# Products of K and V over tokens: sixteen 128-column matmuls split into 32-column ones, head by head

## Chip, cores and metric

The kernel runs on one core of a Trainium2 chip. The metric is the device time of one execution in microseconds (us); lower is better. The number given for the kernel before is the median of three runs.

## What is computed

The input x has 2048 tokens of 512 features. It is normalised per token to xn, and two branches use it:

```python
q = xn @ Wqk + bqk;  k = q
v = silu(xn @ Wv + bv);  u = silu(xn @ Wu + bu)
q, kh, vh = elu(heads(q)), elu(heads(k)), heads(v)       # 16 heads of 32 features
kv  = einsum('bhnd,bhne->bhde', kh, vh)                  # one 32 x 32 block per head
out = einsum('bhnd,bhde->bhne', q, kv)                   # heads joined again: 2048 x 512
s   = (u * (layernorm(out) * ln_g + ln_b)) @ Wo + bo
g   = silu(ffn(xn))                                      # gated, 2048 hidden features
result = x + s * g
```

The change concerns `kv` alone: for each of the 16 heads the sum over all tokens of the outer product of a 32-vector of k and a 32-vector of v.

## The kernel before

All arithmetic runs on one core. Tokens come in four tiles of 512 (`TILE`, counted by t), two tiles to a pass p. Inside a pass the projections (K, U, and the gate and up halves of the feed-forward branch) are run as groups (`run_group`) of seven block products each (Strassen's scheme), and every product is made from three fp32r matmuls of a high and a low part (`product`, lines 1159 to 1161). A group is 42 matmuls with 512 streamed columns. Sync (SP) loads the raw weights, ScalarE (ACT) and GpSimd (POOL) split them into the two parts ahead of their group, and VectorE (DVE) combines the products from the PSUM banks. Every engine has its program written out by hand, in order; engines meet only at semaphores.

K is needed with tokens on the partitions for the sum over tokens. `transpose_k(t)` (line 1251) turns the four 128-token blocks of a tile by TensorE into PSUM banks 4 to 7, and ACT copies them to `knat_home(t)` (`k_nats`, line 684). V has been made in that layout (`v_home(t)`). `accumulate_kv(t)` (line 1255) then waits for both copies and multiplies: m counts four groups of 128 features (four heads each), b counts the four 128-token blocks, and each step is a plain fp32 matmul of 128 tokens x 128 features of K (the loaded weights) by 128 tokens x 128 features of V (streamed), added up over b in a 128 x 128 piece of the bank `kv_bank(t)` (4 or 5). Only the four 32 x 32 blocks on the diagonal of each piece belong to `kv`; the others are products of one head's K with another head's V. `kv_add(t)` (line 973) on DVE takes the diagonal blocks out of the bank with four additions of 32 partitions each into `kvblk` (line 980) and counts `kv_added`. The off-diagonal part of `kvblk` is zero from a memset at the start, and `attend` (line 1299) uses it as a block-diagonal 128 x 128 matrix in pass 1.

TensorE's order in a pass around the change is: the three groups K0, K1 and U0, `transpose_k(2p)`, group U1, `accumulate_kv(2p)`, `transpose_k(2p + 1)`, the group `gate(p, 0)`, `accumulate_kv(2p + 1)`, the group `up(p, 0)`. So `accumulate_kv` runs four times. Behind the first call of a pass the transposes follow without a wait, except that the one into the bank that holds the sums (b = 3) waits for `kv_added`; the second call is followed by a group. On DVE the addition of `kv_add(2p)` stands between the last blocks of the group U1 and the first sum of the group `gate(p, 0)`.

Of the kernel before, what the change touches and what calls it, by code (L numbers as in the profile page):

```python
# [12 lines left out]
P = 128  # L13
# [3 lines left out]
DH = 32  # L17
# [15 lines left out]
def build(nc, x, xT, w_in, w_down, w_v, w_o, bqk, bu, bo, ln_g, ln_b, bv, outT):  # L33
    N, D = x.shape
    NT = N // TILE
    NB = TILE // P
# [10 lines left out]
    with ctx:  # L47
# [47 lines left out]
        bank = [ctx.enter_context(nc.psum_tensor(f"bank{b}", [P, TILE], F32)) for b in range(8)]  # L95
# [91 lines left out]
        def v_home(t):  # L187
            return half_of(f if t < 2 else ra, t % 2)

        def knat_home(t):  # L190
            return half_of(ra if t < 2 else f, t % 2)

        def half_of(region, j):
            return region[:, 4 * j:4 * j + 4, :]
# [73 lines left out]
        def kv_bank(t):  # L268
            return 4 + t % 2
# [886 lines left out]
        def _(pe):  # L1156
# [98 lines left out]
            def accumulate_kv(t):  # L1255
                pe.wait_ge(knat_done, NB * (t + 1))
                pe.wait_ge(v_done, NB * (t + 1))
                for m in range(NK):
                    for b in range(NB):
                        last = pe.matmul(bank[kv_bank(t)][:, m * P:(m + 1) * P],  # L1260
                                         knat_home(t)[:, b, m * P:(m + 1) * P],
                                         v_home(t)[:, b, m * P:(m + 1) * P], start=b == 0, stop=b == NB - 1)
                last.then_inc(kv_ready, 1)

            def project_down(C):
# [74 lines left out]
            for p in range(2):  # L1340
                for i in (2 * p, 2 * p + 1):
                    for b in range(NB):
                        if i == 0 and b == NB - 1:
                            transpose_x(1)
                        project_v(i, b)
                if p == 1:
                    project_down(NCP - 1)
                run_group(group(p, K0))
                run_group(group(p, K0 + 1))
                run_group(group(p, U0))  # L1350
                transpose_k(2 * p)
                run_group(group(p, U0 + 1))
                accumulate_kv(2 * p)
                transpose_k(2 * p + 1)
                run_group(gate(p, 0))
                accumulate_kv(2 * p + 1)
                run_group(up(p, 0))
                for c in range(1, NCP):
                    C = NCP * p + c
                    run_group(gate(p, c))  # L1360
                    project_down(C - 1)
                    if p == 0 and c in (4, 6):
                        transpose_x(c // 2)
                    if p == 1 and c % 2 == 1:
                        attend(c // 2, C - 1)
                    if p == 1 and c % 2 == 0:
                        transpose_z(c // 2 - 1, C - 1)
                    run_group(up(p, c))
# [49 lines left out]
```

## Time and profile before

| what | value |
|---|---|
| median of 3 runs | 727.95 us (726.69 to 728.01) |
| profiled execution, time | 727.36 us |
| profiled execution, span | 725.4 us |
| instructions | 9415 |
| PE (TensorE matmul) busy | 97% of the span |
| DVE, ACT, POOL busy | 62%, 44%, 55% |
| HBM traffic | 100 GB/s over the span |

The profile is one execution on the chip. PE is TensorE's matmuls, PEld its weight loads (LDWEIGHTS), which overlap PE; DVE is VectorE, ACT ScalarE, POOL GpSimd, SP SyncE. "Idle" in brackets is the time an engine stood still before an instruction, with the releaser behind an arrow. Records of matmuls overlap, since matmuls are pipelined: the distance from start to start is what each adds, and the recorded duration is longer than that. The chain of work that ended last is followed back from the last instruction, and its rows give what each stretch adds to the end. Shapes are partitions x elements; "128\*128 128x512" is the weights' shape ahead of the streamed operand's. Line numbers are those of the kernel before.

### The profile page before, as it was taken

The numbers are of one execution on the slowest core, as the hardware profiler recorded it, in microseconds if no ns is written. First come the engines' busy times: TensorE is split into PE (matmuls) and PEld (weight loads), VectorE is DVE, ScalarE is ACT, GpSimd is POOL, SyncE is SP. The second block draws the span as 40 slices with busy tenths as digits, with TensorE's granted clock in tenths as the row PEclk, the third lists the DMA queues.
The fourth block names the chain that finished last, engine by engine and source line by source line (L and its number), as shares of the span: only waits on it lengthen the run. The fifth ranks groups of instructions, "written<-read, shape, count | busy, mean of one in ns | idle before, by whom it ended". The sixth has DMA issues, their size and how long they took to land.

```text
span 725.4 us, 9415 instructions
## 1 busy us (share of the span) xinstructions
PE 706.7 (97%) x3338; PEld 590.7 (81%) x3338; DVE 449.5 (62%) x692; ACT 319.1 (44%) x560; POOL 400.3 (55%) x397
## 2 busy tenths in 40 slices
PE   6999999999999999999999999999999999999997
PEld 6887888888888888877888888788878887888786
DVE  6577236656665584678554365856576666758864
ACT  4669545244262445435487543244143413433340
POOL 4659696365654665546558567445745456334341
PEclk9999999999999999999999999999999999999999
DMA  6104521411211010203046340107101510432683
GB/s 211 65 29 160 180 87 39 154 51 60 79 37 59 30 59 30 88 0 102 29 146 233 117 174 29 59 30 250 69 30 48 214 59 30 145 116 93 253 294 116
DMA packets 21901, 73.49 MB, mean 101 GB/s; under 512 B 2784, under 2 KB 2784, under 8 KB 18912
## 3 DMA queue, kind: packets, MB, share of 16 engines
q1 hardware_dynamic: 21856, 72.89, 28.7%
q8 instruction: 28, 0.46, 0.3%
q14 instruction: 17, 0.14, 0.1%
HBM read 55.06 MB, written 17.83 MB: 100 GB/s over the span
## 4 chain that ended last, share of the span: by engine, by line
PE 83%; DVE 9%; ACT 3%; POOL 2%; issue 2%; DMA 1%; SPq 0%; DVEq 0%; POOLq 0%; ACTq 0%
PE bank L1159 26%; PE bank L1161 26%; PE bank L1160 26%; PE bank L1299 2%; PE bank L1260 2%; POOL wop_lo L455 1%; DVE rb L833 1%; PE bank L1251 1%; PE bank L1308 1%; DMA f<-in_x 1%; DVE f L883 1%; DVE xb_lo L1066 1%; DVE xb_lo L851 1%; DVE hb L992 1%; DVE hb L935 1%
## 5 line engine op out<-in xcount | busy, mean ns | idle before, releaser
L444 POOL TENSOR_TENSOR wop_lo<-raw,wop_hi 128x512 fp32r<-128x512 f32 x80 | 83.0, 1038 | 150.3 <-ACT wop_hi L541 145.8
L1159 PE MATMUL bank<-xt_hi,wop_hi 128*128 128x512 f32 x352 | 137.4, 390 | 5.4 <-DVE u L918 5.4
L1161 PE MATMUL bank<-xt_hi,wop_lo 128*128 128x512 f32 x352 | 137.0, 389 | 0.0
L1160 PE MATMUL bank<-xt_lo,wop_hi 128*128 128x512 f32 x352 | 137.0, 389 | 0.0
L1051 DVE TENSOR_TENSOR f<-f,bank 128x512 f32<-128x512 f32 x112 | 76.9, 687 | 72.2 <-PE bank L1161 72.2
L1159 PE MATMUL bank<-xb_hi,wop_hi 128*128 128x512 f32 x272 | 107.5, 395 | 1.9 <-DVE hb L935 1.4
L1161 PE MATMUL bank<-xb_hi,wop_lo 128*128 128x512 f32 x272 | 105.9, 389 | 0.0
L1160 PE MATMUL bank<-xb_lo,wop_hi 128*128 128x512 f32 x272 | 105.9, 389 | 0.0
L444 POOL TENSOR_TENSOR wop_lo<-wsum,wop_hi 128x512 fp32r<-128x512 f32 x80 | 101.7, 1293 | 0.0
L1161 PE MATMUL bank<-h_hi,wd_lo 128*128 128x512 f32 x256 | 99.6, 389 | 0.0
L1159 PE MATMUL bank<-h_hi,wd_hi 128*128 128x512 f32 x256 | 99.6, 389 | 0.0
L1160 PE MATMUL bank<-h_lo,wd_hi 128*128 128x512 f32 x256 | 99.6, 389 | 0.0
L705 ACT ACTIVATE h_hi<-hb 128x512 fp32r<-128x512 f32 x64 | 38.9, 632 | 120.5 <-DVE hb L992 120.5
L1159 PEld LDWEIGHTS bank<-xt_hi,wop_hi 128*128 128x128 f32 x352 | 66.1, 188 | 20.7 <-DVE u L918 7.0
L461 POOL TENSOR_TENSOR wd_lo<-raw_down,wd_hi 128x512 fp32r<-128x512 f32 x32 | 41.4, 1316 | 74.5 <-ACT wd_hi L574 74.5
L1161 PEld LDWEIGHTS bank<-xt_hi,wop_lo 128*128 128x128 f32 x352 | 66.1, 188 | 13.8
L1160 PEld LDWEIGHTS bank<-xt_lo,wop_hi 128*128 128x128 f32 x352 | 66.1, 188 | 13.5
L935 DVE TENSOR_TENSOR g<-bank,u 128x512 f32<-128x512 f32 x54 | 37.3, 692 | 50.0 <-PE bank L1161 49.9
L1159 PEld LDWEIGHTS bank<-xb_hi,wop_hi 128*128 128x128 f32 x272 | 51.1, 188 | 12.9 <-DVE hb L935 1.9
L1161 PEld LDWEIGHTS bank<-xb_hi,wop_lo 128*128 128x128 f32 x272 | 51.1, 188 | 10.7
L1160 PEld LDWEIGHTS bank<-xb_lo,wop_hi 128*128 128x128 f32 x272 | 51.1, 188 | 10.0
L1160 PEld LDWEIGHTS bank<-h_lo,wd_hi 128*128 128x128 f32 x256 | 48.1, 188 | 10.0
(118 smaller groups left out, 1173.0 us busy)
## 6 DMA issues: line engine op xcount, KB each, us to landing
raw<-in_w_in SPq DMA_DIRECT2D x40, 512.0 KB, 3.6
raw_down<-in_w_down SPq DMA_DIRECT2D x16, 512.0 KB, 3.4
q_dram<-rb SPq DMA_DIRECT2D x4, 1024.0 KB, 4.9
ra<-q_dram SPq DMA_DIRECT2D x4, 1024.0 KB, 7.2
ra<-u_dram SPq DMA_DIRECT2D x4, 1024.0 KB, 5.0
y_dram<-ra SPq DMA_DIRECT2D x3, 1024.0 KB, 9.1
f<-in_x SPq DMA_DIRECT2D x8, 256.0 KB, 6.1
raw<-in_w_v SPq DMA_DIRECT2D x4, 512.0 KB, 5.3
```

The lines of the kernel that those rows point to most:

```text
L444: pool.tensor_tensor(wop(wop_lo, gamma, op, ops), src, f32(wop(wop_hi, gamma, op, ops)), ALU.subtract)\
L455: pool.tensor_tensor(wv_of(wop_lo, p, k, part), raw_v(p, k)[:, part], f32(wv_of(wop_hi, p, k, part)), ALU.subtract).then_inc(w_split, 1)
L461: pool.tensor_tensor(wd_lo[:, u, :], raw_down[:, u, :], f32(wd_hi[:, u, :]), ALU.subtract)\
L705: act.activation(h_hi[:, i, :], hb[:, i, :], ACT.Copy).then_inc(h_rounded, 1)
L833: dve.tensor_scalar(dst[:, b, :], source(b), mean[:, b:b + 1], rstd[:, b:b + 1], ALU.subtract, ALU.mult).then_inc(z_normal, 1)
L935: return dve.tensor_tensor(dst, bank[psum][:, :], u[:, :], ALU.add)
L1051: dve.tensor_tensor(f[:, n, :], f[:, n, :], source, ALU.add).then_inc(f_added, 1)
L1159: pe.matmul(out, w[0], a[0], start=first, stop=False, skip_group_check=onto)
L1160: pe.matmul(out, w[0], a[1], start=False, stop=False, skip_group_check=onto)
L1161: return pe.matmul(out, w[1], a[0], start=False, stop=last, skip_group_check=onto)
L1260: last = pe.matmul(bank[kv_bank(t)][:, m * P:(m + 1) * P], knat_home(t)[:, b, m * P:(m + 1) * P], v_home(t)[:, b, m * P:(m + 1) * P], star ...
L1299: last = pe.matmul(bank[4 + b][:, m * P:(m + 1) * P], half_of(ra, 0)[:, m, b * P:(b + 1) * P], kvblk[:, m, :], start=True, stop=True)
```

## The change

Each matmul of `accumulate_kv` is replaced by four, one per head. Each takes the 32 columns of K of one head as weights and the 32 columns of V of the same head as streamed operand, with all 128 tokens on the partitions, and writes a 32 x 32 block: output partitions 32j to 32j + 31, and the head's own 32 columns in the bank. These are just the blocks that `kv_add` reads; the others are no longer computed. The waits ahead, the order over m and b, the accumulation over b, and the one signal behind the last matmul stay as they are. No other engine's program changes.

```diff
@@ -1257,9 +1257,11 @@
                 pe.wait_ge(v_done, NB * (t + 1))
                 for m in range(NK):
                     for b in range(NB):
-                        last = pe.matmul(bank[kv_bank(t)][:, m * P:(m + 1) * P],
-                                         knat_home(t)[:, b, m * P:(m + 1) * P],
-                                         v_home(t)[:, b, m * P:(m + 1) * P], start=b == 0, stop=b == NB - 1)
+                        for j in range(P // DH):
+
+                            head = slice(m * P + j * DH, m * P + (j + 1) * DH)
+                            last = pe.matmul(bank[kv_bank(t)][j * DH:(j + 1) * DH, head], knat_home(t)[:, b, head],
+                                             v_home(t)[:, b, head], start=b == 0, stop=b == NB - 1)
                 last.then_inc(kv_ready, 1)
```

P is 128, DH is 32, NK and NB are 4.

## Rows read from the trace of the kernel before

**Rows 1.** The page: PE's busy time, granted clock in 40 slices, chain by engine.
```profile
PE 706.7 (97%) x3338; PEld 590.7 (81%) x3338; DVE 449.5 (62%) x692; ACT 319.1 (44%) x560; POOL 400.3 (55%) x397
...
PEclk9999999999999999999999999999999999999999
...
PE 83%; DVE 9%; ACT 3%; POOL 2%; issue 2%; DMA 1%; SPq 0%; DVEq 0%; POOLq 0%; ACTq 0%
```

**Rows 2.** Waits of PE over the span: total us, times, longest us.
```profile
PE bank L1159 <- DVE u L918: 5.4, 4, 1.4
PE bank L1177 <- DVE f L883: 3.9, 3, 2.4
...
PE bank L1159 <- DVE hb L935: 1.4, 1, 1.4
PE bank L1159 <- POOL wop_lo L455: 1.2, 1, 1.2
```

**Rows 3.** The changed line (L1260): durations in ns, then first and last start.
```profile
L1260 PEld LDWEIGHTS bank<-f,ra x64: 187/192/192, 83.7 to 102.3; 128*128 128x128 f32 x64
L1260 PE MATMUL bank<-f,ra x64: 270/275/275, 83.9 to 102.4; 128*128 128x128 f32 x64
L1260 PEld LDWEIGHTS bank<-ra,f x64: 187/192/192, 400.8 to 419.4; 128*128 128x128 f32 x64
L1260 PE MATMUL bank<-ra,f x64: 270/275/275, 401.0 to 419.5; 128*128 128x128 f32 x64
```

**Rows 4.** Timeline of PE around the second call, 97 to 103.3 us: start, length.
```profile
98.52 0.39 PE L1160 MATMUL bank<-xb_lo,wop_hi 128*128 128x512 f32 x1
98.74 0.39 PE L1161 MATMUL bank<-xb_hi,wop_lo 128*128 128x512 f32 x1
98.97 3.73 PE L1260 MATMUL bank<-f,ra 128*128 128x128 f32 x32
102.46 0.48 PE L1159 MATMUL bank<-xb_hi,wop_hi 128*128 128x512 f32 x1
102.77 0.40 PE L1160 MATMUL bank<-xb_lo,wop_hi 128*128 128x512 f32 x1
103.01 0.39 PE L1161 MATMUL bank<-xb_hi,wop_lo 128*128 128x512 f32 x1
```

**Rows 5.** Timeline of all engines just before the first call, 83 to 84.3 us.
```profile
83.26 0.39 PE L1159 MATMUL bank<-xb_hi,wop_hi 128*128 128x512 f32 x1
83.26 0.19 PEld L1160 LDWEIGHTS bank<-xb_lo,wop_hi 128*128 128x128 f32 x1
...
83.48 0.39 PE L1160 MATMUL bank<-xb_lo,wop_hi 128*128 128x512 f32 x1
83.49 0.19 PEld L1161 LDWEIGHTS bank<-xb_hi,wop_lo 128*128 128x128 f32 x1
```

**Rows 6.** The same timeline behind the first call, 87.3 to 90 us.
```profile
87.51 2.09 PE L1251 MATMUL bank<-ident,rb 128*128 128x128 f32 x16
87.71 1.18 DVE L980 TENSOR_TENSOR kvblk<-kvblk,bank 32x128 f32<-32x128 f32 x4 [2.88 <-PE bank L1260]
...
88.94 0.42 PEld L1251 LDWEIGHTS bank<-ident,rb 128*128 128x128 f32 x4 [0.20 <-DVE kvblk L980]
```

**Rows 7.** The chain that ended last, 70 to 110 us: start, us added.
```profile
84.10 3.57 PE bank L1260 x32
...
99.13 3.57 PE bank L1260 x32
```

**Rows 8.** Busy time by engine in windows: first call, group between, second call.
```profile
core 0: us, PE busy (x) PEld busy (x) DVE busy (x) ACT busy (x) POOL busy (x), PEclk, DMA share, GB/s
83.90:87.50 3.60, 3.60 (x33) 3.56 (x33) 0.69 (x1) 1.05 (x2) 0.94 (x2) 1.00 0.28 104
89.40:98.90 9.50, 9.50 (x44) 7.89 (x43) 2.77 (x4) 5.83 (x12) 6.70 (x6) 1.00 0.29 91
98.90:102.50 3.60, 3.60 (x35) 3.56 (x33) 0.69 (x1) 2.36 (x5) 3.52 (x6) 1.00 0.63 208
```

**Rows 9.** The page's DMA queues: packets, MB, share of 16 engines' span.
```profile
q8 instruction: 28, 0.46, 0.3%
```

## Prediction

> **What bounds the kernel now.** I read the page first, then PE's waits, the rows of the changed line, and last the timeline and the chain around it. The page has PE busy for 706.7 of 725.4 us, at full granted clock in every slice, and most of the chain is PE's [rows 1]. The waits show how little slack PE has: the longest sum is 5.4 us in four pieces, and a few others of 1 to 4 us [rows 2]. None lies next to the changed line: in the stretch from 97 to 103 us PE's matmuls start one behind the other without a gap [rows 4], and in the windows around the first two calls PE is busy for the whole of each [rows 8]. So what the changed line takes is on the path, and a microsecond there is a microsecond of the result, unless something else comes late. TensorE's granted clock there is 1.00, the upper of its two levels, 2.4 GHz [rows 8].
>
> The line runs in four calls, two near 84 and 99 us and two near 401 and 416 us [rows 3]. A call has 16 matmuls in the program and 32 records in the trace: each fp32 matmul is recorded as two pairs of weight load and matmul. The chain gives each of the four calls 3.57 us, of which two rows stand here [rows 7], so 3.57 / 32 = 0.1116 us from one pair to the next. The recorded 275 ns [rows 3] is the length of one pipelined record, not the spacing, and must not be multiplied. All four calls together take 4 x 3.57 = 14.3 us, 2% of the span. That is all that the change touches.
>
> **What the change does, part by part.** Per call 16 matmuls become 64, so 32 pairs become 128, if each is split in two as now: 96 more, 384 over four calls. Each loads 32 columns of weights in place of 128 and streams 32 in place of 128. The streamed columns in a call stay as many (16 x 128 = 64 x 32). Three quarters of the products fall away, since the blocks off the diagonal were never read, but a matmul's time here does not follow its products; it follows what is streamed and loaded. So the whole question is the spacing of a 32-column pair.
>
> Price of a pair. The trace has two shapes. A 512-column matmul on fp32r operands follows its predecessor after about 0.227 us (98.52 to 98.74, 102.77 to 103.01, 83.26 to 83.48) [rows 4, 5]; the 128-column fp32 pair takes 0.1116 us, about half, so it acts as if it streamed 256 columns, each column twice. In proportion to columns a 32-column pair is then 111.6 / 4 = 27.9 ns. But if one column goes in per cycle at 2.4 GHz, 512 columns are 213.3 ns and 256 are 106.7, so the spacings hold 13.5 and 4.9 ns more, which may belong to the instruction and not to its columns. Then a 32-column pair, 64 column passes, is 26.7 + 4.9 = 31.6 ns with the surplus of the same operation, and 40.2 ns with that of the other. I take 31.6, as the row it comes from is the very line that is changed. A call is then 128 x 31.6 = 4.04 us, 0.47 us more than now, and four calls 1.9 us more. The ends: 128 x 27.9 = 3.57 us, nothing gained or lost, and 128 x 40.2 = 5.15 us, 6.3 us more in four calls. A gain is not excluded; it is the first rival.
>
> Weight loads. They cost nothing now: the load for the next matmul starts when the one before begins to stream (83.26 and 83.26, 83.48 and 83.49) [rows 5], on PEld beside PE. PEld shows busy for 3.56 of 3.60 us in the call [rows 8], but its records of 192 ns [rows 3] come every 112 ns and overlap each other, so this tells that a load takes at most the spacing of a pair, not how much less. At 32 columns load and stream shrink alike, and the cover stays if both shrink in proportion. If it goes, that is the second rival.
>
> Switching. PE goes from full-width work to 32-column pieces and back, eight times. The trace shows no such switch. The nearest row, from fp32 pairs to fp32r matmuls at the end of the second call, costs nothing: from 98.97 to the second matmul behind the call (102.77) are 3.80 us, which is 3.57 + 0.227 [rows 4]. The other end is that PE lets its results drain first: 275 - 112 = 163 ns each. I take the middle, 0.08 us, since the nearest row changes the operand and not the width; eight are 0.65 us, between 0 and 1.3. The Trainium skill (TensorEngine Tiling, Key Properties) says that a change of tiling mode drains TensorE; by that alone the eight would stand at the upper end, 1.3 us, as an estimate. No row here shows it.
>
> The rest. The two waits ahead of each call and the one signal behind it stay, and no queue and no DMA is moved. VectorE's four additions into kvblk wait for the call's last matmul and start behind it (87.71); the next transposes start at once, and only their last four wait 0.20 us for these additions [rows 6]. Both move with the end of the call, so this wait neither grows nor goes. SP, POOL and ACT feed later groups and only gain time if the call is longer. If it is shorter, POOL has room: 6.70 us busy in the 9.50 us of the group between the calls [rows 8]. The 768 added PE instructions come over the instruction queue, which moved 0.46 MB for 9415 instructions at 0.3% of the engines [rows 9]: some 40 KB more, hidden by an idle queue.
>
> Sum: 1.9 + 0.65 = 2.55 us more. The profiled execution took 727.36 us (span 725.4 and 2.0 around it), so 729.9 us on its scale; the median of the runs, 727.95, is 0.6 us above it, and on that scale I say **730.5 us**, 0.35% slower. About 0.2% (1.5 us) is what a measurement of this kernel can tell from no change, so this is just outside.
>
> **The rivals.**
>
> Heads run beside each other (faster). The four pieces write four different strips of 32 partitions, so they could occupy four strips of the array at a time. The place is inside the call; it decides as soon as a head's first pair starts before the last pair of the head before it has streamed. The two pairs of one head add into the same place and still follow each other. With one of the two hidden behind the neighbour, a call is 64 steps of 31.6 ns = 2.02 us, 1.55 less than now; four calls give -6.2 + 0.65 = -5.5 us: 722.4 us. Against it: in the trace every matmul waits for the spacing of the one before, even where the output bank changes [rows 4]; but all those use the full width, so the rows cannot exclude it. The Trainium skill (TensorEngine Tiling, Key Properties) states that different tiles run loads and matmuls in parallel; by that the gain is there, and no row of this case bears it out so far.
>
> Loads no longer hidden (slower). If at 32 columns load and matmul come one after the other, a pair is 2 x 27.9 = 55.8 ns, a call 7.14 us, and four calls cost 14.3 + 0.65 = 14.9 us: 742.9 us. For it speaks that a quarter of the time per pair leaves a quarter of the room for anything fixed, and that a load's record now is longer (192 ns) than the spacing [rows 3]; against it that load and stream start within 10 ns of each other [rows 5]. A rule beside it, from the Trainium skill (TensorE: Matmul & The Clock Gate, Back-to-back issue gap): 1 to 64 columns cost about 60 cycles whatever their number. Counted once per pass, that estimate makes a pair some 50 ns, near this rival; counted once per pair, it changes nothing. No run here shows either.
>
> The change does not do what it says: a piece costs as much as a full matmul. Then 384 more pairs at 111.6 ns are 42.9 us, with the switches 43.5: 771.5 us. Against it: spacing halves from 512 to 128 columns [rows 4, 7], so columns do count.
>
> **How the numbers follow.** Forecast 0.50, heads side by side 0.24, loads exposed 0.21, full price 0.05. The likeliest case alone spans 728.0 (both lower ends) to 735.5 (6.3 + 1.3). The range 722.4 to 743.0 takes in the two nearer rivals at their prices; left out are the last rival, overlap that is better than one in two, and pairs dearer than 56 ns. Faster by over 0.2%: 0.22 of the first rival and 0.01 of the forecast, 0.23. Within 0.2%: 0.13 of the forecast (pairs under some 30 ns, cheap switches) and 0.02 of a weak overlap, 0.15. Slower: the rest, 0.36 + 0.21 + 0.05 = 0.62.
>
> **What would show it.** In the changed trace the line should have 512 matmul records of 32 columns, and the chain or the timeline a call of about 4.1 us: right between 3.6 and 5.2, overlap below 3, exposed loads near 7, full price at 14. The start of the first full-width matmul behind a call shows the switch. PE's waits should be the same as before; a new wait on DVE kvblk or on POOL behind a call would mean that something hidden has come out. The prediction is wrong if the call's length is right and the total differs by more than 1.5 us from it, or if the pair's spacing is outside 27.9 to 40.2 ns.

## The result and the profile after

The changed kernel takes 718.57 us in the median of six runs against 727.32 us for the kernel before in six: ratio 0.9882, 95% interval 0.9867 to 0.9896, so 1.0% to 1.3% faster. The forecast was 730.5 us and slower, the range 722.4 to 743.0; both are wrong. The profiled execution took 719.32 us, with a span of 717.3 us.

The page of the changed kernel, the lines that answer to [rows 1] and [rows 9]:

```profile
PE 698.0 (97%) x3722; PEld 580.7 (81%) x3722; DVE 450.6 (63%) x692; ACT 319.0 (44%) x560; POOL 401.8 (56%) x397
...
PEclk8999999999999999999999999999999999999999
...
q8 instruction: 31, 0.51, 0.3%
```

PE is as full as before and has 384 records more (3722 less 3338), as worked out ahead; its busy time is down by 8.7 us. The added instructions show as three packets on the instruction queue (31 for 28).

The changed line, now L1263 (durations in ns, first and last start), against [rows 3]:

```profile
L1263 PEld LDWEIGHTS bank<-f,ra x256: 106/109/113, 85.1 to 98.9; 128*32 128x32 f32 x128
L1263 PE MATMUL bank<-f,ra x256: 196/196/217, 85.1 to 98.9; 128*32 128x32 f32 x128
```

The line is doing what the diff says: 32 columns loaded and 32 streamed, 128 pairs a call (256 in two calls). The duration of one record has not fallen by three quarters, only from 275 to 196 ns. Whoever multiplied durations would expect 25 us a call. What counts is the chain, against [rows 7]:

```profile
85.19 1.23 PE bank L1263 x82
...
97.91 1.23 PE bank L1263 x82
```

A call adds 1.23 us where it added 3.57. From the start of one record to the start of the next it is less than 10 ns on average. The timeline of PE around the first call:

```profile
84.80 0.39 PE L1161 MATMUL bank<-xb_hi,wop_lo 128*128 128x512 f32 x1
85.12 1.30 PE L1263 MATMUL bank<-f,ra 128*32 128x32 f32 x128
86.34 2.00 PE L1251 MATMUL bank<-ident,rb 128*128 128x128 f32 x16
88.10 0.48 PE L1159 MATMUL bank<-xb_hi,wop_hi 128*128 128x512 f32 x1
```

and around the second, against [rows 4]:

```profile
97.53 0.39 PE L1161 MATMUL bank<-xb_hi,wop_lo 128*128 128x512 f32 x1
97.84 1.30 PE L1263 MATMUL bank<-f,ra 128*32 128x32 f32 x128
99.07 0.51 PE L1159 MATMUL bank<-xb_hi,wop_hi 128*128 128x512 f32 x1
99.41 0.39 PE L1160 MATMUL bank<-xb_lo,wop_hi 128*128 128x512 f32 x1
```

For the first call the same two edges stand so in PE's timeline of the kernel before:

```profile
83.71 0.39 PE L1161 MATMUL bank<-xb_hi,wop_lo 128*128 128x512 f32 x1
...
89.35 0.48 PE L1159 MATMUL bank<-xb_hi,wop_hi 128*128 128x512 f32 x1
```

This is the whole account. Around the first call, from the last full-width matmul ahead of it to the first matmul of the next group, there were 5.64 us before (83.71 to 89.35) and are 3.30 now (84.80 to 88.10). Around the second, taken to the second matmul of the next group, there were 4.03 us (98.74 to 102.77 in [rows 4]) and are 1.88 (97.53 to 99.41). That is 2.34 + 2.15 = 4.5 us in the pass, and the second pass saves as much: 9.0 in two. The span fell by 8.1. The rest is at the very start: PE's last full-width matmul ahead of the first call starts 1.09 us later in this execution (83.71 to 84.80). Most of that is PE's wait for the first normalised tokens, whose sum was 3.9 us [rows 2] and is now

```profile
PE bank L1177 <- DVE f L883: 4.8, 3, 3.9
```

0.9 us more, on a line far from the change. 9.0 - 1.1 = 7.9, which is the fall of the span to within 0.2 us.

Nothing that was hidden came out. The timeline of all engines around the first call:

```profile
85.12 1.19 PEld L1263 LDWEIGHTS bank<-f,ra 128*32 128x32 f32 x128 [0.35 <-issue]
...
86.45 1.18 DVE L980 TENSOR_TENSOR kvblk<-kvblk,bank 32x128 f32<-32x128 f32 x4 [0.54 <-PE bank L1263]
```

VectorE's additions into kvblk start 0.11 us behind the first of the following transposes (86.34 to 86.45), in place of 0.20 us [rows 6], and the 0.20 us that PE's last four weight loads waited for them no longer shows; that is part of the 2.34. The windows of the changed kernel, against [rows 8] (first call, transposes, group, second call; the third number from the right is the granted clock):

```profile
core 0: us, PE busy (x) PEld busy (x) DVE busy (x) ACT busy (x) POOL busy (x), PEclk, DMA share, GB/s
...
85.12:86.40 1.28, 1.28 (x130) 1.24 (x129) 0.69 (x1) 0.65 (x2) 0.82 (x2) 1.00 0.00 0
86.40:88.10 1.70, 1.70 (x18) 1.65 (x17) 1.14 (x4) 1.34 (x4) 0.00 (x0) 1.00 0.34 124
88.10:97.80 9.70, 9.70 (x45) 7.78 (x43) 2.77 (x4) 6.12 (x13) 6.83 (x6) 1.00 0.54 178
97.80:99.10 1.30, 1.30 (x130) 1.22 (x129) 0.69 (x1) 0.57 (x2) 1.30 (x3) 1.00 0.52 173
```

PE has no gap in any of them, the clock is at its upper level, and POOL still has a third of the group to spare.

### The profile page after: what moved, and what is told of

Same layout as the page of the kernel before. It is cut to its first block, busy times and chain, and to the rows that moved or that the text cites. A ratio compares the mean times of both kernels' runs of the same rounds, so it can differ in the third digit from the quotient of the medians.

```text
span 717.3 us, 10183 instructions
## 1 busy us (share of the span) xinstructions
PE 698.0 (97%) x3722; PEld 580.7 (81%) x3722; DVE 450.6 (63%) x692; ACT 319.0 (44%) x560; POOL 401.8 (56%) x397
## 4 chain that ended last, share of the span: by engine, by line
PE 86%; DVE 8%; POOL 2%; issue 2%; ACT 1%; DMA 1%; SPq 0%; DVEq 0%; POOLq 0%; ACTq 0%
PE bank L1159 27%; PE bank L1161 26%; PE bank L1160 26%; PE bank L1301 2%; POOL wop_lo L455 1%; DVE rb L833 1%; PE bank L1251 1%; PE bank L1177 1%; DMA f<-in_x 1%; PE bank L1310 1%; PE bank L1263 1%; DVE xb_lo L1066 1%; DVE f L883 1%; DVE hb L992 1%; DVE xb_lo L851 1%
## 5 line engine op out<-in xcount | busy, mean ns | idle before, releaser
L1161 PEld LDWEIGHTS bank<-h_hi,wd_lo 128*128 128x128 f32 x256 | 48.1, 188 | 10.0
```

The source lines that it names most:

```text
L1161: return pe.matmul(out, w[1], a[0], start=False, stop=last, skip_group_check=onto)
```

## The experiments

Each kernel was run once with a profile beside a run of the kernel before (725.80 us for the first four, 727.75 for the next three, 727.08 for the last two). A single time is good to one or two microseconds (the six of the kernel before lie between 725.60 and 728.01); the length of a call, read from the trace, is good to some hundredths, so the verdicts rest on that. All edits are to the loops of `accumulate_kv` of the changed kernel.

**Does the saving come from strips running beside each other?** First the same matmuls in another order.

```diff
-                    for b in range(NB):
-                        for j in range(P // DH):
+                    for j in range(P // DH):
+                        for b in range(NB):
```

> The changed kernel with the loops over b and j exchanged: the four token blocks of one head come one after the other, so eight pairs of weight load and matmul in a row go to the same strip of 32 partitions. Same matmuls, same number, same result. Theory (strips run beside each other, a strip works on one pair at a time, about 32 ns each, and matmuls start in order): neighbours in the order share a strip, so the overlap goes, and a call is near 128 x 32 ns = 4.1 us in place of 1.23 in the chain; the time is near 730 us. Rival (a 32-column pair simply costs 8 to 10 ns wherever it goes): the call stays at 1.2 to 1.3 us and the time near 718.6. In between (2 to 3.5 us): each strip has a queue of its own of some depth.

Measured 723.55 us. Then the same order with a single strip:

```diff
-                            last = pe.matmul(bank[kv_bank(t)][j * DH:(j + 1) * DH, head], knat_home(t)[:, b, head],
+                            last = pe.matmul(bank[kv_bank(t)][0:DH, head], knat_home(t)[:, b, head],
```

> As the run with the heads in the outer loop, but all four heads write partitions 0 to 31, so that only one strip is ever used; the sums of three heads in four are left out of what is added up afterwards. Theory: a call of 128 x 32 ns = 4.1 us, and no less, as nothing can run beside it. Rival (pairs are cheap wherever they go): 1.2 to 1.3 us. If the run with the heads outermost stays well below this one, queues per strip explain the difference.

Measured 729.56 us. The chain's rows, first of the heads in the outer loop, then of the single strip:

```profile
84.00 2.67 PE bank L1263 x128
```

```profile
83.87 4.17 PE bank L1263 x128
```

The price of a pair was right: 4.17 us for 128 pairs, 32 ns each, against the 31.6 that was worked out from the old spacing. But it is the price of a pair in one strip. Four strips work side by side, and the changed kernel's 1.23 us is close to 4.17 / 4 = 1.04. The rival that pairs are simply cheap is out: these two runs have the same loads, the same streams and the same order, and differ in the strip alone. The run with heads in the outer loop lies in between, and that says something more. It is 1.50 us shorter than the single strip and has 15 changes of strip in a call, so each change saves 0.10 us, the time of three pairs: eight pairs in a row for one strip did not hold up the next strip until they were done.

**How far does PE look past a pair that waits for its strip?** Runs of 32 pairs, and runs of four:

```diff
-                for m in range(NK):
-                    for b in range(NB):
-                        for j in range(P // DH):
+                for j in range(P // DH):
+                    for m in range(NK):
+                        for b in range(NB):
```

> The changed kernel with the heads in the outermost loop: 32 pairs in a row go to one strip before the next strip's turn. In the run with eight in a row the next strip began when the one before had three pairs left, and a visit lasted 5 x 31.7 ns. Theory (PE looks at most about three pairs past one that waits for its strip): only the three changes of strip give an overlap of three pairs each, so 128 x 31.7 - 9 x 31.7 = 3.77 us from first to last pair, 3.9 in the chain; time near 729. Rival (each strip takes in a fixed share of its run, three in eight): 128 x 31.7 x 5/8 = 2.5 us, near 723.5.

```diff
-                    for b in range(NB):
-                        for j in range(P // DH):
+                    for b0 in (0, 2):
+                        for j in range(P // DH):
+                            for b in (b0, b0 + 1):
...
```

> The order between the changed kernel's and that with heads outermost: two token blocks of a head one after the other, then the next head, so four pairs in a row go to one strip. Theory without queues per strip (in-order start, one pair at a time in a strip): of four pairs only one overlaps with the next strip, so 128 x 32 x 3/4 = 3.1 us a call, near 726. Theory with a queue of some pairs per strip: 1.1 to 1.5 us, near 719. The changed kernel itself has two pairs in a row in one strip and did not suffer.

Measured 729.81 us for runs of 32 and 718.03 for runs of four. The chain's row of the former and the timeline of PE of the latter:

```profile
85.21 3.87 PE bank L1263 x128
```

```profile
83.09 1.48 PE L1263 MATMUL bank<-f,ra 128*32 128x32 f32 x128
84.50 0.77 PE L1251 MATMUL bank<-ident,rb 128*128 128x128 f32 x5
```

Runs of 32 come out at 3.87 us where 3.9 was forecast from a look-ahead of three pairs: three changes of strip save 0.30 us against the single strip, again 0.10 each. A fixed share of the run is out. Runs of four, one pair and three behind it, still overlap nearly in full: 1.41 us from the first start to the next line's, against 1.22 in the changed kernel (85.12 to 86.34). So a strip, or PE for it, takes in about three pairs beyond the one at work, and an order with no more than four pairs in a row for one strip keeps all four busy. The time of 718.03 us is within the spread of the changed kernel's runs, and its calls are 0.2 us longer, so it is no better version. Whether each strip has its own queue or PE one window over all of them stays open; the records do not name the strip.

**What does a strip's pair cost?** Two wide strips in place of four:

```diff
-                        for j in range(P // DH):
+                        for j in range(2):
...
-                            head = slice(m * P + j * DH, m * P + (j + 1) * DH)
-                            last = pe.matmul(bank[kv_bank(t)][j * DH:(j + 1) * DH, head], knat_home(t)[:, b, head],
+                            head = slice(m * P + j * 64, m * P + (j + 1) * 64)
+                            last = pe.matmul(bank[kv_bank(t)][j * 64:(j + 1) * 64, head], knat_home(t)[:, b, head],
```

> Two matmuls of 64 columns into 64 partitions each in place of four of 32: 64 pairs a call. Theory (two wide strips beside each other, each pair streams 64 columns twice, 53.3 + 4.9 = 58 ns): 32 steps x 58 ns = 1.9 us a call, some 2.7 us more than the changed kernel over four calls: near 721.3. Rival (the time follows the number of pairs, 8.6 ns each): 64 x 8.6 = 0.55 us a call, near 716.5. Rival (nothing overlaps at 64): 64 x 58 = 3.7 us, near 728.5.

and 32 columns of weights with 128 streamed columns:

```diff
-                            last = pe.matmul(bank[kv_bank(t)][j * DH:(j + 1) * DH, head], knat_home(t)[:, b, head],
-                                             v_home(t)[:, b, head], start=b == 0, stop=b == NB - 1)
+                            last = pe.matmul(bank[kv_bank(t)][j * DH:(j + 1) * DH, m * P:(m + 1) * P], knat_home(t)[:, b, head],
+                                             v_home(t)[:, b, m * P:(m + 1) * P], start=b == 0, stop=b == NB - 1)
```

> Weights of 32 columns per head as in the change, but each streams all 128 columns of V of its group of four heads, as the kernel before did; output 32 partitions x 128 columns. Theory: four strips beside each other, but each pair streams 128 columns twice, 112 ns, so 32 steps x 112 = 3.6 us a call, no better than before: near 728. Rival (the gain came from smaller weight loads or from instructions that overlap whatever they stream): a call stays well under 2 us. If nothing overlapped it would be 128 x 112 = 14.3 us.

Measured 722.06 and 728.57 us. The chain's rows, two halves and then 128 streamed columns:

```profile
84.84 2.02 PE bank L1263 x64
```

```profile
85.08 3.63 PE bank L1263 x128
```

Both came as the theory had them, 1.9 and 3.6 us, to within 0.1 to 0.2 us. The rival by the number of pairs, 0.55 us for 64, is out by a factor of nearly four. And the second of these runs shows where the saving comes from in the end. It runs four strips beside each other too, and gains nothing, because each strip streams all 128 columns. A group of four heads streams 4 x 32 columns side by side in the change, where it had to stream 128 in one piece before. The products that were thrown away before, three quarters of all, are the saving after all; the strips are what makes leaving them out count.

**What does a load cost?** Full weights, 32 streamed columns, heads outside:

```diff
-                            last = pe.matmul(bank[kv_bank(t)][j * DH:(j + 1) * DH, head], knat_home(t)[:, b, head],
+                            last = pe.matmul(bank[kv_bank(t)][:, head], knat_home(t)[:, b, m * P:(m + 1) * P],
```

> Full weights of 128 columns, 32 streamed columns: each head's V columns are multiplied by all 128 columns of K of its group; the order is heads outside, token blocks inside. 128 pairs a call at full width, so nothing can run beside anything. Theory (a pair costs the longer of load and stream; a 128-column load was always hidden, and its own price is at most the 112 ns of a pair before): between 128 x 32 = 4.1 us (load almost free) and 128 x 112 = 14.3 us (load costs as much as streaming 128 columns); the theory says nearer the upper end, because the records of loads are as much longer than those of 32-column loads (192 against 106 to 113 ns) as 80 ns of streaming: a spacing near 107 ns, 13.7 us a call, near 768. Rival: 4.1 us, near 730.

Measured 812.02 us, 84 us more, and a call of some 22 us, longer than either theory. Windows of this kernel, start, middle and end of the first call:

```profile
82.20:84.20 2.00, 2.00 (x21) 2.00 (x19) 0.69 (x1) 0.95 (x2) 0.83 (x2) 1.00 0.00 0
84.20:99.00 14.80, 14.80 (x86) 14.80 (x85) 0.00 (x0) 0.00 (x0) 0.00 (x0) 0.61 0.31 107
99.00:104.80 5.80, 5.80 (x29) 5.80 (x30) 0.07 (x1) 0.00 (x0) 0.00 (x0) 0.50 0.00 0
```

While the granted clock is 1.00, at the start, records follow each other after about 0.11 us: 2.00 us hold 21 of them, two or three still running from before the window's edge. That is the spacing of the kernel before, though only a quarter of the columns is streamed. What has kept its size is the load, so a load of 128 fp32 columns seems to take such a spacing by itself, and the pair before was bound by its load as much as by its stream. That it is the load is argued and not shown: a fixed price of any full-width pair would look the same in this run. Then, with nothing but such pairs ahead of it, the granted clock fell to 0.50, the lower level of 1.2 GHz, and the spacing doubled (29 records in 5.80 us, about 0.21 us each). The theory's 13.7 us left out the clock. In the changed kernel it does not fall: 1.00 in all the windows above.

**Is there a supply limit?** Each call's work three times over:

```diff
+                for _ in range(3):
+                    for m in range(NK):
+                        for b in range(NB):
+                            for j in range(P // DH):
...
```

> Each call runs its 64 matmuls three times over (each time starting its sums afresh, so the sums are those of the last). This separates what a call costs once from what its pairs cost. Theory (pairs in four strips, 8.3 to 8.7 ns each; once per call some 0.2 us for changing from full width to strips and back): 256 more pairs a call add 2.1 to 2.2 us, so a call is 3.4 us in the chain, and the time near 727.3. Rival (instruction supply runs out once the queue is empty, 17 ns a pair): 256 x 17 = 4.4 us more a call, near 736.

Measured 756.32 us, far from both numbers. The rival had the right mechanism, but its price of 17 ns a pair has no row behind it, and the supply does not run short pair by pair. The timeline of PE in this kernel shows how it does, with the idle time in brackets:

```profile
82.65 0.39 PE L1161 MATMUL bank<-xb_hi,wop_lo 128*128 128x512 f32 x1
82.97 2.03 PE L1264 MATMUL bank<-f,ra 128*32 128x32 f32 x217
87.26 1.28 PE L1264 MATMUL bank<-f,ra 128*32 128x32 f32 x128 [2.26 <-issue]
92.64 0.76 PE L1264 MATMUL bank<-f,ra 128*32 128x32 f32 x39 [4.09 <-issue]
93.33 3.11 PE L1251 MATMUL bank<-ident,rb 128*128 128x128 f32 x16
```

The pairs themselves are as cheap as in the changed kernel: 217 in the first stretch of 2.03 us, of which the last record's own length is 0.20, so 8.4 ns each. But PE then stands still for 2.26 and 4.09 us, and waits for nothing that the profile shows. The stalls are 128 pairs apart, that is 256 instructions of load and matmul. The instruction queue moved 0.51 MB in 31 packets in the changed kernel, 16 KB each, and here it moved

```profile
q8 instruction: 39, 0.64, 0.4%
```

eight packets more for 2048 instructions more, again 256 each. By the DMA records of the trace every stall ends 1.2 to 1.6 us after a packet of this queue has landed. So it looked as if a packet of instructions is used up before the next one lands. PE's waits have eight such stalls in the four calls (us in total, times, longest):

```profile
PE bank L1264 <- issue: 22.9, 8, 4.1
```

With 1024 more pairs at 8.4 ns, 8.6 us, this accounts for all but some 6 of the 37.8 us over the changed kernel. A part of the 6 is the clock. Behind the second stall the window is

```profile
92.60:93.40 0.80, 0.77 (x40) 0.70 (x40) 0.00 (x0) 0.00 (x0) 0.00 (x0) 0.50 0.00 0
```

The granted clock is 0.50 there, after PE had stood still for 4.09 us, and the 16 transposes that follow take 3.11 us where they take 2.00 in the changed kernel.

The theory of supply was put to the test with the same number of instructions at a slower pace, the 64-column form six times over:

```diff
+                for _ in range(6):
+                    for m in range(NK):
+                        for b in range(NB):
+                            for j in range(2):
...
+                                head = slice(m * P + j * 64, m * P + (j + 1) * 64)
+                                last = pe.matmul(bank[kv_bank(t)][j * 64:(j + 1) * 64, head], knat_home(t)[:, b, head],
```

> The 64-column form of the call, run six times over: 384 pairs and 768 instructions a call, as many as in the run that repeated the 32-column call three times, but at 29 ns a pair in place of 8.5. That run stood still for 2 to 4 us at every 128th pair. Theory (PE used up its instructions faster than they are fetched; a block is 16 KB, 256 instructions, that is 128 pairs, and came every 3.5 to 5.4 us): 128 pairs now last 3.7 us, so the stalls come at the same distance of 128 pairs but are far shorter, 0 to 1.7 us each; a call is 384 x 29.1 ns = 11.2 us and at most 3 us of stalls. Rival (the stall belongs to something that repeated work itself brings, whatever its pace): two stalls of 2 to 4 us again in each call.

Measured 760.13 us. The chain's rows for the first call of the pass, and for the second:

```profile
83.65 6.50 PE bank L1264 x217
90.15 0.13 issue
90.28 3.95 PE bank L1264 x128
94.23 0.05 issue
94.28 1.38 PE bank L1264 x39
...
107.13 11.35 PE bank L1264 x384
```

The stalls are at the same places, behind 217 and 128 pairs, and have shrunk to 0.13 and 0.05 us on the chain; the second call has none, and the longest in any of the four calls, in the third, is 0.83 us. So the place belongs to the instruction stream and the length to the pace, as the theory of supply says; here too each stall ends 1.3 to 1.5 us after a packet of the instruction queue has landed. The changed kernel has 256 such instructions a call and gets through without a stall; the profile shows none in its four calls.

## Why the prediction was wrong

**What bounds the kernel** held. The changed line lies on the path, PE has no gap beside it before or after, and a microsecond saved in the call was a microsecond of the result, but for some 1 us that the profiled execution lost at its start.

**The price of a pair** held as a number: 31.6 ns against 4.17 us / 128 = 32.6 ns for the chain of the single strip, its change of width included.

**The sum failed in one step**: "A call is then 128 x 31.6 = 4.04 us". The 128 pairs were put one behind the other because all pairs of the trace before stand so. But all of those use the full width; the text said so itself when it came to the rival, and yet kept the series for the sum. The runs show that the series holds for pairs that share a strip (4.17 us a call) and not for pairs sent to four strips in turn (1.23 us). With four strips the same price gives 32 x 31.6 = 1.01 us a call, 2.56 less than 3.57, and over four calls -10.2 + 0.65 = -9.6 us: 718.4 us on the scale of the median. What came is 718.57, but a hit so close is in part luck: the median of the kernel before is 727.32 over all six runs, so the measured gain is 8.75 us and not 9.6. Nor does the premise that a matmul's time "does not follow its products" carry over to a call: four strips side by side leave out three quarters of the products and the call takes a third of the time, while the run with 128 streamed columns, which computes them all, gains nothing.

**The first rival** named the right mechanism and mis-sized it: "With one of the two hidden behind the neighbour, a call is 64 steps of 31.6 ns = 2.02 us". The two pairs of one head do follow each other in their strip. But PE does not stop there: it goes on to the next heads while pairs wait for their strip, so nearly all the time four strips are at work and not two. This put the low end of the range at 722.4 and left out, in so many words, "overlap that is better than one in two". The Trainium skill (TensorEngine Tiling, Key Properties) states that tiles load and multiply in parallel without limiting it to half; the runs here agree with it, by 4.17 us for one strip against 1.23 for four.

**Switching** was 0.65 us in the sum, 0.16 a call. The first 32-column matmul starts 0.32 us behind the last full-width one (84.80 to 85.12), where 0.23 is the usual spacing: 0.09. The 0.35 us of idle time on PEld, put down to issue, is the same thing seen from the loads: the first one no longer starts under the matmul ahead of it, as loads do otherwise [rows 5]. Behind the call, the trace after has 1.22 us from the first start of the call to the first transpose, and 32 groups of four at 32 ns would be 1.02; part of the 0.2 left may be the change back. So the middle between the two ends was about right, and the drain named by the Trainium skill (TensorEngine Tiling, Key Properties) may be in it, though no run separates it from other costs of the change.

**Loads no longer hidden** did not happen: 32 ns a pair in a single strip leaves no room for 27.9 of load and 27.9 of stream in turn. The rule set beside it, that 1 to 64 columns cost about 60 cycles (the Trainium skill, TensorE: Matmul & The Clock Gate, Back-to-back issue gap), would be 25 ns a matmul at 2.4 GHz as an estimate. It is not contradicted within a strip (32 ns). Across strips matmuls start less than 10 ns apart, so as a limit on PE as a whole it does not hold here.

**The rest** held: kvblk, POOL and the DMA queues stayed hidden. The instruction queue did too, but not for the reason given. Its 0.3% share says nothing about a burst; the call of 128 pairs is short enough. In the run of three times over the earliest stall came behind 155 pairs, in the second call.

## What to carry to other kernels

Where a full-width matmul computes blocks that nobody reads, matmuls of one 32-column block each, sent to the four strips of output partitions in turn, ran in a third of the time here, 1.23 us for 3.57; the price to reckon with is that of a pair in its strip, 32 ns, divided by four, and about 0.2 us for going to narrow matmuls and back. Check that both operands shrink: with 32 columns loaded and 128 streamed nothing was gained. Keep runs for one strip short (four pairs in a row were still fine, eight cost half of the overlap), and keep bursts of such small matmuls short too: with 384 pairs in a row PE ran out of instructions and stood still for 2 to 4 us at a time, and behind a stall of 4.09 us it went on at the lower clock.

## What the runs showed of the hardware that was not expected

Matmuls for different strips overlap even when several in a row go to one strip: about three waiting pairs are taken in (3.87 us for runs of 32, 2.67 for runs of eight, 1.41 for runs of four).

PE can use up instructions faster than they arrive: at 8.4 ns a pair it stalled for 2.26 and 4.09 us, 128 pairs apart; at 29 ns a pair the stalls in the same places were 0.13 and 0.05 us. Each stall ended 1.2 to 1.6 us after a packet of 16 KB on the instruction queue had landed.

A load of 128 fp32 columns seems to take a spacing of about 0.11 us, as long as the 128-column matmul that hid it; with 32 columns streamed behind such loads the granted clock fell from 1.00 to 0.50 within the call, and the spacing doubled.
